# A four-layer WKV and mixture-of-experts kernel: scans made one layer ahead, in pairs, with g kept in SBUF

### Which function is being tuned?

```python
def _bi_wkv(r, k, v, w, u, time_emb):            # r = x, k = v = fside, per layer
    tf = sigmoid(sum(time_emb, axis=-1))[:, None, None]
    decay = exp(-exp(w))[None, :] * (0.5 + 0.5 * tf[:, :, 0])
    ek = exp(minimum(k, 30.0)); ekv = ek * v
    # step: a = a * decay + ekv_t ; b = b * decay + ek_t
    _, (nf, df) = lax.scan(step, init, (ekv_t, ek_t))
    _, (nb, db) = lax.scan(step, init, (ekv_t, ek_t), reverse=True)
    euk = exp(minimum(u + k, 30.0))
    num = nf + nb - ekv + euk * v
    den = df + db - ek + euk
    return sigmoid(r) * (num / maximum(den, 1e-08)) * (0.8 + 0.2 * tf)

for l in range(4):                               # experts, top-k, hidden, shared expert:
    x = x + ffn[l](_bi_wkv(x, k, k, w[l], u[l], cond))   # (16,4,256,no) (8,2,256,no) (16,2,176,yes) (8,2,512,yes)
# ffn: top-k routing, h = t @ w1[e], act(h), y = act @ w2[e], sum of gate * y (+ shared expert)
```

### Which lines change?

- The number of blocks is exact: 47, 23, 31 and 23. The hardware loops are gone: every block is written out.
- The scans of layer l+1 are made within layer l's block loop, 8 units as 4 pairs (two batch rows of one chunk). A pair is cut into 9 phases, and `pair_steps` says after which block's activation VectorE runs each: 0.85, 1.75 and 1.3 phases a block in the layers 0, 1 and 2.
- The backward scan starts from the forward scan's last value and takes the forward result times (1 - decay squared), made by ScalarE, as input; so it gives the sum of both directions. GpSimd's two adds a unit are gone. There are still four scans a unit. ek and ekv are made again for each pair, from a k loaded for it.
- g stays in SBUF: no write to DRAM and no load. Layer 1's weights are loaded in layer 0's loop, an expert every 6 blocks, the last one after its scans.
- Three h banks in PSUM for the narrow layers (four before); the bank set free takes the transposed g. In the layers 1 and 2 the copy of the transposed activation goes from VectorE to ScalarE.
- Layer 0's start: its first half is taken through transposes, squares and logits while the last pairs are scanned; the logits are made from r and scaled by the inverse root afterwards; GpSimd splits the biases, VectorE did.

```diff
...
-        routed = (topk * N + experts * (P - 1)) // P
-        self.nb = -(-routed // RING) * RING
+        self.nb = (topk * N + experts * (P - 1)) // P
+        self.cols = self.nb + self.nb % 2
...
-class Blk:
...
-def run_blocks(eng, lo, hi, n, step):
-    turns = (hi - lo) // RING
-    for r in range(0, lo):
-        step(Blk(r))
-    with eng.Fori(0, turns) as turn:
-        for u in range(RING):
-            step(Blk(lo + u, turn))
-    for r in range(lo + turns * RING, n):
-        step(Blk(r))
...
+PAIRS_PER_LAYER = 4
+PHASES = 9
+H_BANKS = 3
+class Pair:
+    def __init__(self, l, p):
+        self.l, self.p, self.n = l, p, l * PAIRS_PER_LAYER + p
+        self.chunk, self.batch = p % C, p // C * 2
+        self.group = l * C + self.chunk
+    def column(self, i):
+        return self.group * B + self.batch + i
+def h_bank(l, g):
+    return (g % 2 * 2, 2) if L[l].up > 512 else (g % H_BANKS, H_BANKS)
+def pair_steps(l):
+    first = (2, 1, 1)[l]
+    per_step = (0.85, 1.75, 1.3)[l]
+    return {(p, k): first + int((p * PHASES + k) / per_step) for p in range(PAIRS_PER_LAYER) for k in range(PHASES)}
...
-        g_dram = dram("g_dram", [LAYERS * N, D])
...
+        QUAD = 4 * T
+        nd = [[quad(work[:, 2 * p * QUAD:(2 * p + 1) * QUAD]) for p in range(4)]] + [[quad(route[:, (p % 2) * QUAD:(p % 2 + 1) * QUAD]) for p in range(4)]] * 3
+        kv = [[quad(work[:, (2 * p + 1) * QUAD:(2 * p + 2) * QUAD]) for p in range(4)]] + [[quad(route[:, 3 * QUAD:4 * QUAD])] * 4] * 3
+        weighed = [quad(arena[:, ARENA - QUAD:])] * 2 + [quad(route[:, 2 * QUAD:3 * QUAD])] * 2
...
+        g_ps = ps[5]
...
-            def write_g(n):
-                l, c, b = n // (C * B), n // B % C, n % B
-                sp.wait_ge(s_gst, n + 1)
-                row = l * N + b * T
-                sp.dma_start(g_dram[row:row + T, c * P:(c + 1) * P].rearrange("(j p) q -> p j q", p=P), gst[:, n % 2, :, :]).then_inc(s_gout[n % 2], 16)
...
-            def load_g(l):
-                sp.dma_start(g_sb, g_dram[l * N:(l + 1) * N, :].rearrange("(j p) d -> p j d", p=P)).then_inc(s_gin, 16)
...
+                if l == 0 and r % 6 == 4 and r // 6 < L[1].slots - 1:
+                    sp.wait_ge(s_tin, F + r)
+                    load_w(1, r // 6, r // 6 + 1)
...
+                    sp.wait_ge(s_gst, PAIRS_PER_LAYER * (l + 1))
                     load_acc(l)
...
-                    if l == 1:
-                        load_g(1)
-                        load_w(1, 0, L[1].slots)
...
+                if l == LAYERS - 1:
+                    break
+                sp.wait_ge(s_emap, l + 1)
+                load_k(Pair(l + 1, 0))
+                added = [pair_steps(l)[p, 5] for p in range(PAIRS_PER_LAYER - 1)]
+                for r in range(ly.nb):
+                    load_late(l, r)
+                    if r in added:
+                        q = Pair(l + 1, added.index(r) + 1)
+                        sp.wait_ge(s_add, q.n)
+                        load_k(q)
+                if l == 0:
+                    sp.wait_ge(s_gst, PAIRS_PER_LAYER * 2)
+                    load_w(1, L[1].slots - 1, L[1].slots)
...
-                    if l == 0 and r == 0:
-                        add_scans(pool, Unit(FIRST + 1))
-                    if l == 0 and r % 2:
-                        n = AFTER - 1 + (r - 3) // 2
-                        if n < UNITS:
-                            add_scans(pool, Unit(n))
...
+            def transpose_pair(q):
+                bank = ps[2 + q.p % 2] if q.l == 0 else g_ps
+                pe.wait_ge(s_g, q.n + 1)
+                if q.n >= 2:
+                    pe.wait_ge(s_gst, q.n - 1 if q.l == 0 else q.n)
+                for i in range(2):
+                    for j in range(2):
+                        mm = pe.transpose(bank[:, (2 * i + j) * P:(2 * i + j + 1) * P], nd[q.l][q.p][:, 0, i, j * P:(j + 1) * P], ident[:, :])
...
-                def step(b):
-                    inside = b.turn is not None
-                    up_expert = expert(b) if inside or b.r < ly.nb else None
-                    down_expert = expert(b.add(-3)) if inside or b.r >= 3 else None
-                    if not inside and b.r == 0:
-                        transpose_in(b)
-                    if l == 0 and b.r >= G_STEP and b.r % 2:
-                        n = FIRST + (b.r - G_STEP) // 2
-                        if inside or n < UNITS:
-                            pe.wait_ge(s_tT, b.value(1) if inside else min(b.r + 1, ly.nb))
-                            transpose_g(Unit(n, b.turn))
...
+                transpose_in(0)
+                made = pair_steps(l) if l < LAYERS - 1 else {}
+                for r in range(ly.nb + 3):
+                    if r < ly.nb:
+                        up_expert = expert(r)
+                    if r >= 3:
+                        down_expert = expert(r - 3)
+                    if r + 1 < ly.nb:
+                        transpose_in(r + 1)
+                    if r < ly.nb:
+                        up(r, up_expert)
+                    if 2 <= r < ly.nb + 2:
+                        transpose_act(r - 2)
+                    if r >= 3:
+                        down(r - 3, down_expert)
+                    for p in range(PAIRS_PER_LAYER):
+                        if made and r == min(made[p, PHASES - 1] + 1, ly.nb + 2):
+                            transpose_pair(Pair(l + 1, p))
...
+            def exps(q):
+                sc.wait_ge(s_k[q.p], 16 * (q.l + 1))
+                if q.l and q.n >= 2:
+                    sc.wait_ge(s_g, q.n - 1)
+                sc.activation(nd[q.l][q.p][:, 1, :, :], kv[q.l][q.p][:, 0, :, :], ACT.Exp)
+                sc.activation(kv[q.l][q.p][:, 1, :, :], kv[q.l][q.p][:, 0, :, :], ACT.Exp, bias=uu_flat[:, q.group:q.group + 1]).then_inc(s_ex, 1)
+            def weigh(q, i):
+                u = 2 * q.n + i
+                sc.wait_ge(s_fwd, u + 1)
+                if u >= 2:
+                    sc.wait_ge(s_bwd, u - 1)
+                col = q.column(i)
+                sc.activation(weighed[q.l][:, i, :, :], nd[q.l][q.p][:, :, i, :], ACT.Copy, scale=gain[:, col:col + 1]).then_inc(s_weighed, 1)
+            def stage(q):
+                bank = ps[2 + q.p % 2] if q.l == 0 else g_ps
+                sc.wait_ge(s_gtr, q.n + 1)
+                if q.l:
+                    sc.wait_ge(s_xinw, 16 * q.l)
+                    sc.wait_ge(s_map, q.l)
+                to = g_sb[:, 2 * q.batch:2 * q.batch + 4, q.chunk * P:(q.chunk + 1) * P]
+                sc.activation(to, bank[:, :].rearrange("p (j q) -> p j q", j=4), ACT.Copy).then_inc(s_gst, 1)
+            def sigmoids(l):
+                for h in range(PARTS):
+                    sc.wait_ge(*((s_x, 16) if l == 0 else (s_xr, PARTS * (l - 1) + h + 1)))
+                    sc.activation(token_part(sg, h), token_part(x_sb, h), ACT.Sigmoid).then_inc(s_sg, 1)
...
-                for h in range(PARTS if l else 0):
...
+                    if not made:
+                        continue
+                    for p in range(PAIRS_PER_LAYER):
+                        if r == (0 if p == 0 else made[p - 1, 6]):
+                            exps(Pair(l + 1, p))
+                        if r == made[p, 1]:
+                            weigh(Pair(l + 1, p), 0)
+                        if r == made[p, 2]:
+                            weigh(Pair(l + 1, p), 1)
+                        if r == min(made[p, PHASES - 1] + 1, ly.nb + 2):
+                            stage(Pair(l + 1, p))
...
+            products = {}
+            def pair_phase(q, k):
+                n_d, k_v, back = nd[q.l][q.p], kv[q.l][q.p], weighed[q.l]
+                if k == 0:
+                    ve.wait_ge(s_ex, q.n + 1)
+                    if q.l and q.n >= 2:
+                        ve.wait_ge(s_gtr, q.n - 1)
+                    ve.tensor_scalar(n_d[:, 1, :, :], n_d[:, 1, :, :], EXP30, None, ALU.min)
+                    link(ve.tensor_scalar(k_v[:, 1, :, :], k_v[:, 1, :, :], EXP30, None, ALU.min))
+                    tt(n_d[:, 0, :, :], n_d[:, 1, :, :], k_v[:, 0, :, :], ALU.mult)
+                    products[q.n] = tick(tt(k_v[:, 0, :, :], k_v[:, 1, :, :], k_v[:, 0, :, :], ALU.mult))
+                if k in (1, 2):
+                    i = k - 1
+                    dec = decay_flat[:, q.column(i):q.column(i) + 1].to_broadcast([P, T])
+                    ve.wait_ge(s_v, products[q.n])
+                    ve.tensor_tensor_scan(n_d[:, 0, i, :], dec, n_d[:, 0, i, :], 0.0, ALU.mult, ALU.add)
+                    ve.tensor_tensor_scan(n_d[:, 1, i, :], dec, n_d[:, 1, i, :], 0.0, ALU.mult, ALU.add).then_inc(s_fwd, 1)
+                if k in (3, 4):
+                    i = k - 3
+                    dec = decay_flat[:, q.column(i):q.column(i) + 1].to_broadcast([P, T - 1])
+                    ve.wait_ge(s_weighed, 2 * q.n + i + 1)
+                    for m in range(2):
```

(203 more changed lines are left out.)

565 lines of the change are left out of this document (203 added, 362 removed).

### What does the profiler show before the change?

One profiled execution on the slowest core, in us unless ns is written; L12 is line 12 of the kernel. 1 busy time (PEld: TensorE's weight loads), 2 busy tenths in 40 slices (PEclk: granted clock), 3 DMA queues, 4 the chain that ended last, 5 costly groups with the idle time before them and its releaser, 6 DMA issues.

```text
span 848.6 us, 11595 instructions
## 1 busy us (share of the span) xinstructions
PE 610.6 (72%) x2500; PEld 374.4 (44%) x2513; DVE 449.3 (53%) x1004; ACT 283.1 (33%) x639; POOL 406.2 (48%) x345
## 2 busy tenths in 40 slices
PE   0014259788878876228996499989919999999991
PEld 0003225455445444214564455555515656666661
DVE  7998889999999997351221361222225102222121
ACT  3023025455646543203333253333324222222220
POOL 3220067868877774024776042887712302444422
PEclk9999999999999999558999598999959999999996
DMA  8922113455443433988985644876586201223216
GB/s 304 412 68 74 29 53 67 93 120 95 83 94 63 70 70 51 309 311 210 245 200 65 202 117 127 194 161 159 106 268 250 76 25 26 44 45 50 40 23 173
DMA packets 75604, 109.77 MB, mean 129 GB/s; under 512 B 12576, under 2 KB 66944, under 8 KB 74800
## 3 DMA queue, kind: packets, MB, share of 16 engines
q1 hardware_dynamic: 50992, 74.92, 26.2%
q0 software_dynamic: 24576, 34.42, 24.2%
HBM read 73.97 MB, written 35.35 MB: 129 GB/s over the span
## 4 chain that ended last, share of the span: by engine, by line
PE 39%; DVE 29%; DMA 13%; issue 9%; POOL 5%; ACT 2%; SPq 2%; DVEq 1%; ACTq 0%; POOLq 0%
PE ps L706 16%; PE ps L730 8%; DVE arena L995 6%; PE ps L616 4%; DMA xg<-xin_dram,idx_map 4%; DMA acc_dram<-yb,idx_map 3%; POOL acc_dram L537 3%; PE ps L633 3%; DVE arena L986 3%; DVE act L1206 2%; DVE arena L970 2%; DVE act L1204 2%; DVE arena L971 2%; DVE arena L969 2%; PE ps L717 2%
## 5 line engine op out<-in xcount | busy, mean ns | idle before, releaser
L537 POOL DMA_INDIRECT acc_dram<-yb,idx_map x128 | 207.1, 1618 | 193.3 <-ACT yb L893 161.9
L706 PE MATMUL ps<-arena,tT 128*128 x608 | 275.6, 584 | 0.8 <-issue 0.2
L528 POOL DMA_INDIRECT xg<-xin_dram,idx_map x128 | 133.9, 1046 | 88.3 <-DVE idx_map L1159 50.5
L730 PE MATMUL ps<-arena,aT 128*128 (+1 forms) x608 | 161.1, 390 | 0.0
L1219 DVE COPY aT<-ps 128x128 f32<-128x128 f32 (+2 forms) x80 | 36.1, 452 | 220.7 <-PE ps L717 220.7
L706 PEld LDWEIGHTS ps<-arena,tT 128*128 128x128 f32 x608 | 111.2, 196 | 82.1 <-issue 73.0
L869 ACT ACTIVATE s<-ps 128x256 f32<-128x256 f32 (+2 forms) x128 | 52.2, 407 | 186.6 <-PE ps L706 159.2
L730 PEld LDWEIGHTS ps<-arena,aT 128*128 128x128 f32 (+1 forms) x608 | 103.6, 191 | 20.7 <-issue 11.4
L893 ACT ACTIVATE yb<-ps,xg 128x256 f32<-128x256 f32 x128 | 60.8, 475 | 123.1 <-PE ps L730 119.0
L686 PE MATMUL ps<-ident,xg 128*128 128x128 f32 x256 | 54.1, 294 | 40.8 <-DMA xg<-xin_dram,idx_map 18.9
L717 PEld LDWEIGHTS ps<-ident,act 128*128 128x128 f32 (+1 forms) x304 | 38.7, 138 | 81.4 <-issue 43.8
(11 more groups left out here) (160 smaller groups left out, 697.3 us busy)
## 6 DMA issues: line engine op xcount, KB each, us to landing
arena<-in_w SPq DMA_DIRECT2D x4, 3072.0 KB, 20.0
arena<-in_w SPq DMA_DIRECT2D x2, 6144.0 KB, 22.0
arena<-in_w SPq DMA_DIRECT2D x17, 480.0 KB, 4.3
arena<-in_w SPq DMA_DIRECT2D x10, 768.0 KB, 4.8
xin_dram<-route SPq DMA_DIRECT2D x4, 1024.0 KB, 10.3
acc_dram<-x_sb SPq DMA_DIRECT2D x4, 1024.0 KB, 12.7
x_sb<-acc_dram SPq DMA_DIRECT2D x16, 256.0 KB, 4.3
route<-acc_dram SPq DMA_DIRECT2D x16, 256.0 KB, 5.0
```

The source lines that it names most:

```text
L528: pool.indirect_dma_start(out=xg[:, q, 0:ly.row], out_offset=None, in_=xin_dram[l], in_offset=bass.IndirectOffsetOnAxis(ap=idx_map[:, r:r ...
L537: pool.indirect_dma_start(out=acc_dram[l][q], out_offset=bass.IndirectOffsetOnAxis(ap=idx_map[:, r:r + 1].bitcast(U32), axis=0), in_=yb[:, ...
L706: mm = pe.matmul(to[:, 0:w], tT[:, a, c, :], W[l][:, bass.ds(e, 1), w1_at(c) + o:w1_at(c) + o + w].rearrange("p o n -> p (o n)"), start=(c ...
L730: mm = pe.matmul(y_ps[a][:, 0:D], aT[0:w, a, j, :], W[l][0:w, bass.ds(e, 1), w2_at(j):w2_at(j) + D].rearrange("p o n -> p (o n)"), start=( ...
```

### How long did it take before?

| | us |
|---|---|
| time, median of 3 runs (856.45 to 862.59) | 857.0 |
| the profiled execution: its time | 850.47 |
| the profiled execution: its span | 848.6 |
| start to the first expert matmul of layer 0 (its start in the chain) | 117.4 |
| stretch of layer 0's blocks (48), 117 to 345 | 228.0 |
| from there to layer 1's blocks, 345 to 392 | 47.0 |
| layer 1's blocks (24), 392 to 460 and a short drain | 68.0 |
| on to layer 2's blocks, 460 to 514, with a shared expert | 54.0 |
| layer 2's blocks (32), 514 to 618 | 104.0 |
| on to layer 3's blocks, 618 to 691, with a shared expert | 73.0 |
| layer 3's blocks (24), 691 to 826 | 135.0 |

### What was predicted before the run?

The prediction took layer 0's loop as bound by VectorE (busy 208.60 of 228 us), with TensorE taking over after the change. Its terms, 50 + 11 + 8 - 8 - 4 + 12 = 69 us, gave 857 - 69 = 788 us, range 768 to 820.

### Faster or slower?

Run time went down by 4.2%.

The kernel took 823.6 us after the change and 857.6 us before it, timed together, each a median of four. One of the four executions after the change, at 1151.07 us on a granted clock of 0.593, is slow; without it the median is 821.3 us, and the ratio to before is 0.958, with a 95% interval of 0.951 to 0.965. The forecast was 788 us, with a range of 768 to 820: the direction was right, the gain about half of what was expected. The profiled execution took 818.1 us with a span of 816.4.

The account below looks back on a forecast made before the run.

Parts of the forecast that it names:

- Layer 0's loop turns from VectorE-bound to TensorE-bound, 50 us: Layer 0's block loop: 8 scan units stay of about 23, TensorE sets the pace, 170 us for about 220, gaining 50.
- The start, 8 us: Layer 0's start: half of the transposes and logits hide behind the scans, saving about 8 us.
- One block less in each loop, 12 us for the layers 1 to 3: Loops of the layers 1 to 3: one block less in each saves about 3 + 3 + 6 = 12 us.
- The front of layer 1 gets 11 us shorter, since g is not loaded and the write of the input is not held up: Ahead of layer 1: g's load (7.9 us) goes, the input's write (16.1 us) gets the queues alone; 11 us for both.
- Layer 1's loop loses 8 us, layer 2's 4, before the block saved: Loops of layers 1 and 2: moved scans load VectorE to 73 us in layer 1's 68, ScalarE stalls for k; 8 and 4 lost.
- The strongest way to end slower: Layers 1 and 2: in-order queues leave 16 scan units unhidden, giving back 112 us, time 888 us; slower by over 1%: 0.03.

### Why was the prediction right in direction and wrong in size?

A block loop is measured here from the input transpose of its first block to that of its last. The kernel became 4.2% faster (0.951 to 0.965 of the time before) because layer 0's block loop is no longer bound by VectorE. Before, about 23 scan units ran in it, VectorE was busy 198.2 of the loop's 207.9 us, and a block took 4.4 us. After, 8 units run there, VectorE is busy 107.0 of 160.6 us, TensorE 153.9, and a block takes 3.5 us. About half of that gain is given back in the loops of the layers 1 and 2, which grew by 28.4 us although each has one block less, mostly because ScalarE's part of the moved scans holds up the blocks: with that part alone left out, these two loops took 16.3 + 8.8 = 25.1 us less.

The span fell by 32.2 us in the profiled executions, where 69 were forecast. Of the 36.8 us between the two, 22.4 lie in the loops of the layers 1 and 2 and 13.4 in the front of layer 1; these are the two steps that failed.

Point by point:

- **Layer 0's loop turns from VectorE-bound to TensorE-bound, 50 us.** Right: 47.3 in the loop and 5.9 in its drain. The time from one block to the next was taken as 3.45 us; it is 3.3 undisturbed and 3.5 in the mean. With the scans left out of all loops the loop still takes 152.3 us, so only 8.3 us of it is due to the scans that stayed, and 7.8 of them went when only ScalarE's exponentials and weighings were left out.
- **The start, 8 us.** Near: 6.7.
- **One block less in each loop, 12 us for the layers 1 to 3.** Right where it can be seen alone: 5.9 of 6 us in layer 3. With no scans, layer 1's loop fell from 69.9 to 63.7 us, of which one block is 3.0; the first four steps from block to block make up 2.7 more (8.5 us against 11.2).
- **The front of layer 1 gets 11 us shorter, since g is not loaded and the write of the input is not held up.** Wrong: from the last scaled block of layer 0 to layer 1's first block it took 43.7 us before and 46.1 after. The step read two durations off the chain of waits (7.9 and 16.1 us) as if they were time on the path. The idle times beside them in the timeline before say otherwise:

```profile
355.01 2.50 DVE L934 TENSOR_TENSOR route<-route 128x512 f32<-128x512 f32 x4 [2.28 <-DMA route<-g_dram]
...
373.67 0.36 DVE L934 TENSOR_TENSOR xg<-slot_f,iota_row 128x192 f16<-128x192 f32 x1 [1.56 <-DMA xin_dram<-route]
```

  VectorE had waited 2.28 us for g and 1.56 us for the write; the rest ran beside other work. At most 3.8 us could be won. The wait for g did go. The other 1.56 brought nothing: from the router's first maximum to the row at 373.67 it took 10.0 us with that wait, and 10.1 after the change without it, as operations of the norm now stand there. Reading layer 0's output back and adding it up took 1.6 us longer (17.0 against 15.4). And the router's 32 matmuls took 3.0 us longer in the profiled execution, at half clock. The windows over them, the kernel before and then after:

```profile
359.00:363.10 4.10, 4.02 (x35) 3.93 (x33) 2.16 (x15) 2.37 (x3) 1.68 (x1) 0.92 1.11 480
```

```profile
298.50:305.40 6.90, 6.83 (x33) 6.73 (x32) 0.03 (x1) 5.36 (x19) 0.00 (x0) 0.50 0.79 262
```

  At a granted clock of 0.92 (near 2.4 GHz) they took 3.8 us, at 0.50 (1.2 GHz) 6.8. TensorE had stood still for 18.3 us ahead of the transposes that lead up to them after the change, and for 18.9 us in the kernel before. The half clock is not a property of the change: in a kernel with the change, and with only the loads of k moved to the start of each loop, the same 32 matmuls took 3.8 us at a granted clock of 0.94, after 18.1 us of standing still, and 6.8 us in the five other kernels made from the changed one. What decides between the two stays open.
- **Layer 1's loop loses 8 us, layer 2's 4, before the block saved.** Here the direction was right and the size was the largest miss: +19.1 and +9.3 us net of that block, where +5 and +1 were forecast. The mechanism was half named. The main term was VectorE's load (56 us of scans beside 16.64 of activations and copies, so 73 in a stretch of 68), with the waits of ScalarE for k as an addition. The load itself was taken too high: VectorE was busy 55.9 us in layer 1's loop, 8.8 of it without scans (16.64 had counted a copy that the change gives to ScalarE) and 47.1 for the pairs, which is below even the 69.9 us of the loop before. The runs turn the cause round. With VectorE's part of the pairs kept and ScalarE's exponentials and weighings left out, layer 1's loop took 72.7 us, against 89.0 in the changed kernel and 63.7 with no scans: 16.3 of the 25.3 us that the pairs cost there are ScalarE's, and 8.8 of the 9.2 in layer 2. VectorE was as busy in that run as in the changed kernel (56.3 against 55.9 us).
- **How ScalarE holds up the blocks.** It issues in order, and its copy of the next block's transposed input is what TensorE waits for (13.6 us in layer 1's loop). In front of such copies the change puts, for each pair, a table switch, a wait for a k asked for late, the exponentials, a switch back, and two waits for VectorE's forward scans. Taking away one of these gave 4.3 us (activation function a plain copy, so no switch), 3.1 us (weighing one block later) or 2.3 us (k loaded at the loop's start) in layer 1's loop. All three together gave 18.2, the loop took 70.8 us, and TensorE's wait for the copy fell to 0.8 us. The sum of the single savings, 9.7 us, understates the three together by nearly half: where one wait is taken away, another still holds the same blocks. With the table switches gone alone (10.3 us of loads), ScalarE's wait for k rose from 5.6 to 11.2 us; with the weighing a block later alone, its waits for the forward scans fell from 12.7 to 2.4 us, but the wait for k rose to 8.3. In layer 2's loop the three gave 4.5 us, and 4.3 us of ScalarE's share are left without an isolated cause.
- **The strongest way to end slower** was that none of the scans in the layers 1 and 2 is hidden, 112 us. It did not happen: these pairs cost 25.3 + 9.2 = 34.5 us of it.

The Trainium skill, page "ScalarE: Activation LUTs", section "What ACT_TABLE_LOAD costs", puts the load at about 1283 ns and a switch with its drain at about 2.66 us. The trace here agrees on the first number (1283 ns in each of the 12 loads ahead of the pairs' exponentials). It shows no such drain around it: at 328.70 us the load follows within 0.02 us on an activation that ends at 328.68, and the next activation starts at 330.00, 0.02 us after the load. Here the measurement decides: the engine's own time for a switch is 1.28 us in this kernel.

### What carries over to other kernels?

When work moves into a loop that has idle engines, ask of each helper engine not how busy it gets, but what it will stand still for in program order, and whose next step is written behind that: in layer 1's loop an engine busy 50 of 89 us set the pace. Ask early for what an in-order engine waits for, place each hand-over one step later than the earliest possible, and take such waits away together before judging one of them, as a single one can hide behind the next. Of the three taken away here, two leave the results as they are; the plain copy in place of the activation function does not, so the 797.1 us of the kernel with all three show what the waits cost and are no time to be had as it stands. And a transfer's duration in the chain is not its price; the idle time of the engine that waited for it is.

### What did the runs show of the hardware that was not expected?

- Three kinds of waits and switches of ScalarE that gave 4.3, 3.1 and 2.3 us singly gave 18.2 us together in the same loop; taking the switches away alone lengthened the wait for k from 5.6 to 11.2 us.
- The same 32 small matmuls took 3.8 us at a granted clock of 0.92 and 6.8 us at 0.50, after idle times of TensorE that differed by only 0.6 us (18.9 and 18.3) ahead of 16 transposes. In a variant of the changed kernel they took 3.8 us at 0.94 after 18.1 us of idle time.
- A plain copy on ScalarE took as long as Gelu on the same 128x256 elements (0.38 us).
